# Bilinear interaction of 32 fields: one semaphore for each step in place of running counts, and full-height transposes of the fields

## The chip, the cores and the metric

The kernel runs on one core of a Trainium2 chip. The core has five engines with instruction streams of their own: TensorE (PE; its weight loads are listed apart as PEld), VectorE (DVE), ScalarE (ACT), GpSimd (POOL) and SyncE (SP), which here only issues transfers. 16 transfer (DMA) engines move data between the main memory and the core's own memory. An engine waits for another by a semaphore that has to reach a value. The metric is the device time of one execution in microseconds.

## The reference, cut to what matters

`r_feature_emb` holds 2048 samples of 32 fields of 64 numbers, `W` holds one 64x64 matrix for each of the 496 pairs of fields (i < j). All is float32.

```python
idx_i = jnp.asarray(PAIRS[:, 0])
idx_j = jnp.asarray(PAIRS[:, 1])
v_i = feature_emb[:, idx_i, :]
v_j = feature_emb[:, idx_j, :]
proj = jnp.einsum('bpd,ped->bpe', v_i, W)
return proj * v_j
```

The result has 2048 x 496 x 64 numbers, 260 MB; the inputs are 16.8 MB and 8.1 MB.

## The kernel before

**Tiles and steps.** The samples are cut into 16 tiles of 128 (`TILES`), one sample on each of the 128 partitions. Tiles are named by a pair (r, b): tile s = 2r + b. Tiles 0, 1, 14 and 15 are written out on TensorE and ACT (0 and 1 on VectorE and GpSimd); the others run in a loop over r with two tiles a pass, so that r is a register there. A tile is cut into 42 steps (`cut_steps`, `NS`): a step takes one field i and up to 16 fields j > i (the last two steps take several small i). A step's result goes into one of three pairs of accumulator banks (`proj`, `UNITS`), the even and odd halves of W in one bank each.

**Who does what in a step.** TensorE multiplies (`project`, line 270): two matmuls, one for each half of 64 rows, with the turned field `s_turned` as the loaded weights and `w_turned` moving. VectorE multiplies the bank pair with the fields j and writes into `out_chunk` (line 380). In every fourth step (`relief`, 10 of 42, in all tiles but the first) ACT copies the bank pair to `out_chunk` (line 317) and GpSimd multiplies there (line 350).

**Turning.** A matmul needs the fields with the embedding on the partitions. TensorE turns them by transposes into the bank pair `turned` (`turn_group`, line 245), 8 fields to a group (`TURNED`), 4 groups a tile, and ACT copies the group to `s_turned` (`keep_group`, line 309). The group for a later step, and group 0 of the next tile, is turned among the steps (`later_order`). In the first tile the 31 pieces of W are turned too (`turn_w`, line 230; `keep_w`, line 300) through the same bank pair, in the order of `first_order`. A group takes 16 transposes of 64x64 before: 8 fields, each in two halves of 64 samples.

**Storing.** A tile's 42 steps make 8 chunks (`CHUNKS`), each stored by one transfer that SP issues (line 208) when the chunk's last products are there. There are 4 chunk buffers (`OUT_RING`); before it writes into one again, VectorE or ACT waits for the store of 4 chunks ago (`wait_chunk_free`, semaphores `stored`). SP loads the next tile's fields at the start of a tile (line 203).

**Waiting.** Before, one semaphore counts all banks turned (`bank_turned`), one all banks copied (`bank_kept`), one all steps multiplied on TensorE (`proj_ready`), one all products of VectorE (`product_ready`) and one all copies of ACT (`relief_copied`). A wait names the running count that its event has, worked out by `group_event` and `products_before`. In the loop that count depends on r, and is made in a register ahead of the wait.

## Time and profile before

| | us |
|---|---|
| median of 3 runs | 700.74 (698.56 to 700.86) |
| the profiled execution | 701.89 |
| its span, first to last instruction | 698.6 |

| engine | busy us in the span | instructions |
|---|---|---|
| PE | 558.7 | 4216 |
| DVE | 471.0 | 586 |
| POOL | 283.1 | 158 |
| ACT | 214.0 | 246 |

The busy time of PE counts matmuls that wait in its pipeline, so it is an upper value. The page also shows the span in 40 equal slices; a digit in the DMA row is the mean busy share of the 16 transfer engines in tenths. The table of stretches gives the same for any stretch: busy time and number of instructions of each engine, the granted clock of TensorE, the share of the 16 transfer engines and what they moved. The share can pass 1.00 a little in short stretches. In the list of waits a line says which engine (and line of the kernel) stood idle until whom, the sum, how many times, and the longest.

### The profile page before, as it was taken

The page shows a single profiled execution, that of the slowest core. Times are in us where ns is not written, and L with a number is a line of the kernel's source. Part 1 is how long each engine was busy: PE and PEld are TensorE (multiplying, and loading weights), DVE is VectorE, ACT ScalarE, POOL GpSimd, SP SyncE. Part 2 cuts the span into 40 slices and gives each one's busy share as a digit, 9 for nine tenths or more (in the row PEclk, how much of TensorE's full clock was granted, in tenths as well). Part 3 has the DMA queues.
Part 4 walks back from the last instruction along what each step waited for, and adds up shares of the span by engine and source line. Part 5 has one row for each costly group of instructions (what it writes and reads, how often), then busy time and mean ns, then how long its engine had stood idle before and what let it go on. Part 6 is the DMA issues. An engine that isn't in the chain of part 4 may idle for free.

```text
span 698.6 us, 11478 instructions
## 1 busy us (share of the span) xinstructions
PE 558.7 (80%) x4216; PEld 310.6 (44%) x4216; DVE 471.0 (67%) x586; ACT 214.0 (31%) x246; POOL 283.1 (41%) x158
## 2 busy tenths in 40 slices
PE   5989896977869888796977969788696887869781
PEld 3445453534436344453534536344453534536351
DVE  2869775866757767575766857667485866757771
ACT  3443232322323323232322323223232322323220
POOL 0002544443443544444443444544344443444550
PEclk9999999999999999999998999999899999999995
DMA  9999999999999999999999999999999999999995
GB/s 321 414 417 382 406 428 432 433 420 429 423 418 412 387 430 413 431 425 394 429 395 432 388 413 426 414 427 388 427 410 384 431 427 428 392 417 426 413 420 230
DMA packets 25365, 285.25 MB, mean 408 GB/s; under 512 B 2816, under 2 KB 2816, under 8 KB 7040
## 3 DMA queue, kind: packets, MB, share of 16 engines
q1 hardware_dynamic: 23760, 282.08, 97.2%
q10 hardware_dynamic: 1584, 2.88, 1.1%
q8 instruction: 14, 0.23, 0.1%
q14 instruction: 7, 0.06, 0.0%
HBM read 24.90 MB, written 260.05 MB: 408 GB/s over the span
## 4 chain that ended last, share of the span: by engine, by line
issue 46%; POOL 36%; PE 8%; DMA 5%; ACT 1%; POOLq 1%; DVE 1%; SPq 0%; DVEq 0%; ACTq 0%
POOL out_chunk L350 36%; PE proj L270 6%; DMA out_dram<-out_chunk 4%; PE turned L230 2%; DMA w_stage<-w_dram 1%; ACT w_turned L300 1%; DVE out_chunk L380 1%; POOLq L347 1%; PE turned L245 1%; ACT s_turned L309 0%; ACT out_chunk L317 0%; SPq L213 0%; POOLq L359 0%; DVEq L121 0%; SPq L194 0%
## 5 line engine op out<-in xcount | busy, mean ns | idle before, releaser
L270 PE MATMUL proj<-w_turned,s_turned 64*128 64x320 f32 (+15 forms) x2944 | 528.6, 493 | 113.9 <-DVE out_chunk L380 78.1
L380 DVE TENSOR_TENSOR out_chunk<-proj,v 128x832 f32<-128x832 f32 (+11 forms) x586 | 471.0, 845 | 213.9 <-DMA out_dram<-out_chunk 118.4
L350 POOL TENSOR_TENSOR out_chunk<-out_chunk,v 128x640 f32<-128x640 f32 (+7 forms) x150 | 282.2, 1882 | 397.3 <-ACT out_chunk L317 397.3
L270 PEld LDWEIGHTS proj<-w_turned,s_turned 64*128 64x128 f32 x2944 | 264.6, 197 | 320.1 <-DVE out_chunk L380 144.2
L317 ACT COPY out_chunk<-proj 128x640 f32<-128x640 f32 (+7 forms) x150 | 135.8, 905 | 375.3 <-DMA out_dram<-out_chunk 201.4
L309 ACT COPY s_turned<-turned 128x1024 f32<-128x1024 f32 x64 | 65.1, 1018 | 66.7 <-PE turned L245 66.7
L245 PEld LDWEIGHTS turned<-identity,v 64*128 64x128 f32 x1024 | 43.4, 140 | 29.8 <-issue 24.8
L245 PE MATMUL turned<-identity,v 64*128 64x64 f32 x1024 | 43.3, 224 | 5.5 <-DMA v<-emb_dram 5.4
L300 ACT COPY w_turned<-turned 128x512 f32<-128x512 f32 x31 | 18.2, 587 | 22.8 <-PE turned L230 22.8
L230 PEld LDWEIGHTS turned<-identity,w_stage 64*128 64x128 f32 x248 | 12.0, 147 | 23.2 <-issue 21.9
L230 PE MATMUL turned<-identity,w_stage 64*128 64x64 f32 x248 | 15.0, 242 | 5.8 <-ACT s_turned L309 2.2
L309 ACT ACT_TABLE_LOAD x1 | 1.3, 1283 | 0.7 <-PEq L397 0.7
L341 POOL TENSOR_SCALAR_AFFINE_SELECT identity<-identity 128x128 f32<-128x128 f32 x1 | 0.3, 294 | 0.2 <-POOL identity L339 0.2
L339 POOL MEMSET identity<- 128x128 f32 x1 | 0.2, 205 | 0.3 <-POOLq L397 0.3
L344 POOL MEMSET v<- 128x64 f32 x2 | 0.2, 152 | 0.0
L397 POOL MEMSET const-float32-0.0<- 128x1 f32 x1 | 0.1, 99 | 0.2 <-issue 0.2
L397 POOL MEMSET const-bfloat16-1.0<- 128x1 bf16 x1 | 0.1, 102 | 0.0
L397 POOL MEMSET const-uint8-127<- 128x1 uint8 x1 | 0.1, 102 | 0.0
L397 POOL MEMSET const-float32-1.0<- 128x1 f32 x1 | 0.1, 99 | 0.0
## 6 DMA issues: line engine op xcount, KB each, us to landing
out_dram<-out_chunk SPq DMA_DIRECT2D x32, 2112.0 KB, 15.2
out_dram<-out_chunk SPq DMA_DIRECT2D x16, 2240.0 KB, 14.7
out_dram<-out_chunk SPq DMA_DIRECT2D x16, 2016.0 KB, 14.4
out_dram<-out_chunk SPq DMA_DIRECT2D x16, 1952.0 KB, 18.0
out_dram<-out_chunk SPq DMA_DIRECT2D x16, 1888.0 KB, 16.8
out_dram<-out_chunk SPq DMA_DIRECT2D x16, 1824.0 KB, 17.5
out_dram<-out_chunk SPq DMA_DIRECT2D x16, 1728.0 KB, 14.7
v<-emb_dram SPq DMA_DIRECT2D x15, 1024.0 KB, 17.2
```

Of the source, the lines that this page charges most:

```text
L230: last = pe.transpose(turned[:, half, m * HALF:(m + 1) * HALF], w_stage[rows, k % W_STAGES, cols(2 * m, 2)], identity[rows, rows])
L245: last = pe.transpose(turned[:, half, k * HALF:(k + 1) * HALF], v[b][batch, cols(g * TURNED + k, 2)], identity[batch, batch])
L270: last = pe.matmul(proj[:, t % UNITS, half, at * HD:(at + n) * HD], s_turned[rows, window // TURNED, window % TURNED, :], w_turned[rows, p ...
L300: nc.scalar.copy(kept, turned[:, :, 0:BANK // 2].rearrange("p h (m x) -> p h x m", x=HALF)).then_inc(bank_kept, 1)
L309: nc.scalar.copy(s_turned[:, g].rearrange("p k (h x) -> p h k x", h=2), turned[:].rearrange("p h (k x) -> p h k x", x=HALF)).then_inc(bank ...
L317: nc.scalar.copy(by_parity(out_chunk[:, chunk_of[t] % OUT_RING, in_chunk(t):in_chunk(t) + n * D]), proj[:, t % UNITS, :, 0:n * HD]).then_i ...
L339: nc.gpsimd.memset(identity[:], 0.0).then_inc(identity_cleared, 1)
L341: nc.gpsimd.affine_select(out=identity[:], in_=identity[:], compare_op=ALU.not_equal, fill=1.0, base=0, pattern=[[-1, P]], channel_multipl ...
L347: pool.wait_ge(relief_copied, products_before(r, b, t)[1] + 1)
L350: nc.gpsimd.tensor_tensor(chunk, chunk, v[b][:, padded(j, n)], ALU.mult).then_inc(relief_ready, 1)
L380: last = nc.vector.tensor_tensor(by_parity(out_chunk[:, c % OUT_RING, to:to + n * D]), proj[:, t % UNITS, :, at * HD:(at + n) * HD], by_pa ...
L397: nc = bacc.Bacc("TRN2", target_bir_lowering=False, num_devices=1)
```

## The change

Each step has semaphores of its own: `proj_ready[t]` and `unit_read[t]` for the 42 steps, `group_turned[g]` and `group_kept[g]` for the 4 groups, and `w_bank_turned` and `w_bank_kept` for the pieces of W. Each is raised once a tile, and is awaited at the tile's number (s + 1, or s for the tile before). Whoever read the bank pair of step t, VectorE or ACT, raises `unit_read[t]`. TensorE waits for a group only in the step that needs it first. A group is turned by 8 transposes of 128x128, four to a bank, and ACT copies it in straight order. The program's semaphores grow from 40 to 129.

```diff
@@ -140,11 +140,12 @@
-        bank_turned = sem("bank_turned")
-        bank_kept = sem("bank_kept")
-        proj_ready = sem("proj_ready")
-        product_ready = sem("product_ready")
-        relief_copied = sem("relief_copied")
+        w_bank_turned = sem("w_bank_turned")
+        w_bank_kept = sem("w_bank_kept")
+        group_turned = [sem(f"group_turned{g}") for g in range(NG)]
+        group_kept = [sem(f"group_kept{g}") for g in range(NG)]
+        proj_ready = [sem(f"proj_ready{t}") for t in range(NS)]
+        unit_read = [sem(f"unit_read{t}") for t in range(NS)]
...
@@ -201,10 +193,9 @@
-                    on_dve, on_pool = products_before(r, b, ts[-1] + 1)
-                    sp.wait_ge(product_ready, on_dve)
+                    sp.wait_ge(unit_read[max(t for t in ts if not relieved(r, b, t))], s + 1)
                     if any(relieved(r, b, t) for t in ts):
-                        sp.wait_ge(relief_ready, on_pool)
+                        sp.wait_ge(relief_ready, relieved_before(r, b, ts[-1] + 1))
...
@@ -223,42 +214,42 @@
             def turn_w(k):
                 pe.wait_ge(w_loaded[k % W_STAGES], 16 * (k // W_STAGES + 1))
-                pe.wait_ge(bank_kept, event_of[("w", k)])
+                if k > 0:
+                    pe.wait_ge(w_bank_kept, k)
+                g = max(g for kind, g in first_events[:event_of[("w", k)]] if kind == "v")
+                pe.wait_ge(group_kept[g % NG], 1 + g // NG)
...
                 for k in range(TURNED):
-                    for half in range(2):
-                        batch = slice(half * HALF, (half + 1) * HALF)
-                        last = pe.transpose(turned[:, half, k * HALF:(k + 1) * HALF],
-                                            v[b][batch, cols(g * TURNED + k, 2)], identity[batch, batch])
-                last.then_inc(bank_turned, 1)
+                    bank, at = k * P // BANK, k * P % BANK
+                    last = pe.transpose(turned[:, bank, at:at + P], v[b][:, cols(g * TURNED + k, 2)], identity[:])
+                last.then_inc(group_turned[g], 1)
...
-                kept = group_event(r, b, needs_group[t]) + 1
+                if t == 0 or needs_group[t] > needs_group[t - 1]:
+                    pe.wait_ge(group_kept[needs_group[t]], s + 1)
                 if is_first(r, b):
-                    kept = max(kept, event_of[("w", (first_pair[t] + sizes[t] - 1) // W_PAIRS)] + 1)
-                pe.wait_ge(bank_kept, kept)
-                if t >= UNITS or not is_first(r, b):
-                    user = (r, b, t - UNITS) if t >= UNITS else (*before(r, b), t - UNITS + NS)
-                    on_dve, on_pool = products_before(*user)
-                    if relieved(*user):
-                        pe.wait_ge(relief_copied, on_pool + 1)
-                    else:
-                        pe.wait_ge(product_ready, on_dve + 1)
+                    pe.wait_ge(w_bank_kept, needs_w[t])
+                if t >= UNITS:
+                    pe.wait_ge(unit_read[t - UNITS], s + 1)
+                elif not is_first(r, b):
+                    pe.wait_ge(unit_read[t - UNITS + NS], s)
...
@@ -295,27 +286,27 @@
             def keep_group(r, b, g):
                 s = 2 * r + b
-                act.wait_ge(bank_turned, group_event(r, b, g) + 1)
+                act.wait_ge(group_turned[g], s + 1)
                 if not is_first(r, b):
-                    act.wait_ge(proj_ready, (s - 1) * NS + done_with[g])
-                nc.scalar.copy(s_turned[:, g].rearrange("p k (h x) -> p h k x", h=2),
-                               turned[:].rearrange("p h (k x) -> p h k x", x=HALF)).then_inc(bank_kept, 1)
+                    act.wait_ge(proj_ready[done_with[g] - 1], s)
+                nc.scalar.copy(s_turned[:, g].rearrange("p k x -> p (k x)"),
+                               turned[:].rearrange("p h x -> p (h x)")).then_inc(group_kept[g], 1)
...
```

On TensorE, at the head of the loop over r (step 0 of an even tile, then group 1, then steps 1 and 2), the listing of the kernel before reads as follows; a semaphore name behind "waits" is what the row waits for:

```order
L288 ISA
L261 ISA [waits bank_kept]
L270 MATMUL proj<-w_turned,s_turned 128x512 [waits product_ready]
L270 MATMUL proj<-w_turned,s_turned 128x512
L245 MATMUL turned<-identity,v 128x64 x16
L261 REGISTER_ALU [waits bank_kept]
L270 MATMUL proj<-w_turned,s_turned 128x480 [waits product_ready]
```

The same place in the changed kernel, whose lines are numbered anew (L261 is the matmul of `project`, L240 the transpose of a group):

```order
L279 ISA
L261 MATMUL proj<-w_turned,s_turned 128x512 [waits unit_read39,group_kept0]
L261 MATMUL proj<-w_turned,s_turned 128x512
L240 MATMUL turned<-identity,v 128x128 x8
L261 MATMUL proj<-w_turned,s_turned 128x480 [waits unit_read40]
L261 MATMUL proj<-w_turned,s_turned 128x480
```

Nothing changed its place; the register rows and the waits for `bank_kept` ahead of each step are gone, and the group has 8 rows of 128 columns in place of 16 of 64.

On TensorE in the first tile, around the turning of group 1, the kernel before has:

```order
L270 MATMUL proj<-w_turned,s_turned 128x416 [waits product_ready,bank_kept]
L270 MATMUL proj<-w_turned,s_turned 128x416
L245 MATMUL turned<-identity,v 128x64 [waits bank_kept,v_first_loaded1]
L245 MATMUL turned<-identity,v 128x64 x15
L270 MATMUL proj<-w_turned,s_turned 128x416 [waits product_ready,bank_kept]
L270 MATMUL proj<-w_turned,s_turned 128x416
L230 MATMUL turned<-identity,w_stage 128x64 [waits bank_kept,w_loaded11]
```

And the changed kernel there (L224 turns a piece of W):

```order
L261 MATMUL proj<-w_turned,s_turned 128x416 [waits unit_read6,w_bank_kept]
L261 MATMUL proj<-w_turned,s_turned 128x416
L240 MATMUL turned<-identity,v 128x128 [waits w_bank_kept,group_kept0,v_first_loaded1]
L240 MATMUL turned<-identity,v 128x128 x7
L261 MATMUL proj<-w_turned,s_turned 128x416 [waits unit_read7,w_bank_kept]
L261 MATMUL proj<-w_turned,s_turned 128x416
L224 MATMUL turned<-identity,w_stage 128x64 [waits group_kept1,w_bank_kept,w_loaded11]
```

The sequence is the same; the one count of copied banks has become two semaphores, and the full-height transposes stand between matmuls that work on half the height.

On ACT in the loop, from the relief of step 0 over group 1 to the relief of step 4, the kernel before has:

```order
L317 COPY out_chunk<-proj 128x2x512 [waits proj_ready]
L306 ISA
L308 ISA [waits bank_turned]
L309 COPY s_turned<-turned 128x2x8x64 [waits proj_ready]
L315 REGISTER_ALU [waits stored1]
L317 COPY out_chunk<-proj 128x2x480 [waits proj_ready]
```

The changed kernel has on ACT at that place (L308 is the relief's copy, L300 the group's):

```order
L308 COPY out_chunk<-proj 128x2x512 [waits proj_ready0]
L300 COPY s_turned<-turned 128x1024 [waits proj_ready30,group_turned1]
L308 COPY out_chunk<-proj 128x2x480 [waits proj_ready4,stored1]
```

The copies keep their order, and the rows that made the counts are gone.

## Rows read from the trace of the kernel before

**Rows 1.** The page: slices, queues (packets, MB, share of 16 engines), totals.

```profile
DMA  9999999999999999999999999999999999999995
DMA packets 25365, 285.25 MB, mean 408 GB/s; under 512 B 2816, under 2 KB 2816, under 8 KB 7040
q8 instruction: 14, 0.23, 0.1%
HBM read 24.90 MB, written 260.05 MB: 408 GB/s over the span
```

**Rows 2.** Stretches of 42 us in the middle, and the end.

```profile
core 0: us, PE busy (x) PEld busy (x) DVE busy (x) ACT busy (x) POOL busy (x), PEclk, DMA share, GB/s
...
146.00:188.00 42.00, 33.40 (x248) 18.27 (x248) 28.59 (x36) 12.61 (x14) 18.80 (x10) 0.96 1.01 428
...
314.00:356.00 42.00, 33.80 (x252) 18.47 (x248) 28.73 (x36) 12.77 (x14) 18.80 (x10) 0.96 1.00 413
...
482.00:524.00 42.00, 33.95 (x246) 19.28 (x248) 28.88 (x36) 12.72 (x14) 18.82 (x10) 0.92 0.97 402
```

**Rows 3.** Stretches of 1 us at the end, the same columns.

```profile
690.00:691.00 1.00, 0.00 (x0) 0.00 (x0) 0.00 (x0) 0.00 (x0) 0.00 (x0) 0.50 0.67 281
691.00:692.00 1.00, 0.00 (x0) 0.00 (x0) 0.00 (x0) 0.00 (x0) 0.00 (x0) 0.50 0.10 45
...
693.00:694.00 1.00, 0.00 (x0) 0.00 (x0) 0.00 (x0) 0.00 (x0) 0.00 (x0) 0.50 0.08 34
...
697.00:698.00 1.00, 0.00 (x0) 0.00 (x0) 0.00 (x0) 0.00 (x0) 0.00 (x0) 0.50 0.04 17
```

**Rows 4.** Timeline from 683.5 on: start, us, engine, line, operation.

```profile
683.90 1.02 DVE L380 TENSOR_TENSOR out_chunk<-proj,v 128x256 f32<-128x256 f32 x4 [0.59 <-PE proj L270]
684.95 0.33 SPq L208 DMA_DIRECT2D out_dram<-out_chunk  x1
```

**Rows 5.** The page: issues of the most frequent store: count, size, us to landing.

```profile
out_dram<-out_chunk SPq DMA_DIRECT2D x32, 2112.0 KB, 15.2
```

**Rows 6.** Waits from 314 to 356 us: sum, times, longest.

```profile
ACT out_chunk L317 <- DMA out_dram<-out_chunk: 14.4, 4, 4.3
PEld proj L270 <- DVE out_chunk L380: 12.4, 16, 3.9
...
DVE out_chunk L380 <- DMA out_dram<-out_chunk: 8.7, 5, 3.3
...
PE proj L270 <- DVE out_chunk L380: 5.6, 3, 3.3
```

**Rows 7.** Groups from 314 to 356 us: busy us, mean ns, idle before.

```profile
L270 PE MATMUL proj<-w_turned,s_turned 64*128 64x448 f32 (+15 forms) x188 | 33.3, 493 | 8.2 <-DVE out_chunk L380 5.6 <-ACT out_chunk L317 2.5
...
L309 ACT COPY s_turned<-turned 128x1024 f32<-128x1024 f32 x4 | 4.1, 1017 | 3.9 <-PE turned L245 3.9
...
L245 PE MATMUL turned<-identity,v 64*128 64x64 f32 x64 | 2.6, 222 | 0.0
```

**Rows 8.** Timeline: groups and a store in the first tile, and a group in steady work.

```profile
5.38 1.12 PE L245 MATMUL turned<-identity,v 64*128 64x64 f32 x16 [5.38 <-DMA v<-emb_dram]
...
24.11 0.71 PE L245 MATMUL turned<-identity,v 64*128 64x64 f32 x16
...
52.70 9.72 SPq L208 DMA_DIRECT2D out_dram<-out_chunk  x3
...
341.04 0.66 PE L245 MATMUL turned<-identity,v 64*128 64x64 f32 x16
```

**Rows 9.** Stretches of 2 us in the first tile, columns as in rows 2.

```profile
50.00:52.00 2.00, 1.96 (x23) 1.15 (x24) 1.04 (x2) 0.83 (x2) 0.00 (x0) 1.00 0.91 387
52.00:54.00 2.00, 2.00 (x26) 1.21 (x24) 1.87 (x2) 1.11 (x2) 0.00 (x0) 1.00 0.53 222
```

**Rows 10.** Waits of the whole run, the one with no releaser in the profile.

```profile
PEld proj L270 <- issue: 94.9, 322, 3.8
```

More of the change, by code:

```diff
@@ L66, in bilinear_interaction @@
     relief = [t for t in range(NS) if t % RELIEF_EVERY == 0 and len(steps[t]) == 1]
-    ND, NR = NS - len(relief), len(relief)
+    NR = len(relief)
     NG = F // TURNED
@@ L166, in order, with relieved_before @@
                     if not (last and kind == "v" and n == NG)]
-        def group_event(r, b, g):
-            if is_first(r, b):
-                return event_of[("v", g)]
-            return (2 * r + b) * NG + NW + g
         def relieved(r, b, t):
             return t in relief and not is_first(r, b)
-        def products_before(r, b, t):
-            if is_first(r, b):
-                return t, 0
-            on_pool = sum(n < t for n in relief)
-            return (2 * r + b) * ND + NR + t - on_pool, (2 * r + b - 1) * NR + on_pool
+        def relieved_before(r, b, t):
+            return (2 * r + b - 1) * NR + sum(n < t for n in relief)
         def wait_chunk_free(eng, r, b, c):
@@ L231, in turn_w @@
                                             w_stage[rows, k % W_STAGES, cols(2 * m, 2)], identity[rows, rows])
-                last.then_inc(bank_turned, 1)
+                last.then_inc(w_bank_turned, 1)
             def turn_group(r, b, g):
@@ L272, in project @@
                                          w_turned[rows, pair * HD:(pair + n) * HD], start=True, stop=True)
-                last.then_inc(proj_ready, 1)
+                last.then_inc(proj_ready[t], 1)
             def super_tile(r, b, last=False):
@@ L297, in keep_w @@
             def keep_w(k):
-                act.wait_ge(bank_turned, event_of[("w", k)] + 1)
+                act.wait_ge(w_bank_turned, k + 1)
                 kept = w_turned[:, k * BANK:(k + 1) * BANK].rearrange("p (h x m) -> p h x m", h=2, m=W_ROWS // 2)
-                nc.scalar.copy(kept, turned[:, :, 0:BANK // 2].rearrange("p h (m x) -> p h x m", x=HALF)).then_inc(bank_kept, 1)
+                nc.scalar.copy(kept, turned[:, :, 0:BANK // 2].rearrange("p h (m x) -> p h x m", x=HALF)).then_inc(w_bank_kept, 1)
                 if k + W_STAGES < NW:
@@ L346, in multiply @@
             def multiply(r, b, t):
-                pool.wait_ge(relief_copied, products_before(r, b, t)[1] + 1)
+                pool.wait_ge(unit_read[t], 2 * r + b + 1)
                 (_, j, n, _), = steps[t]
@@ L376, in super_tile @@
                             dve.wait_ge(v_first_loaded[k], 16)
-                    dve.wait_ge(proj_ready, s * NS + t + 1)
+                    dve.wait_ge(proj_ready[t], s + 1)
                     for _, j, n, at in steps[t]:
@@ L382, in super_tile @@
                                                        by_parity(v[b][:, padded(j, n)]), ALU.mult)
-                    last.then_inc(product_ready, 1)
+                    last.then_inc(unit_read[t], 1)
             super_tile(0, 0)
```

11 lines of the change are left out of this document (6 added, 5 removed).

## The prediction

> **What bounds the kernel now.** I read first the page's slices and transfer totals [rows 1], then the busy time per stretch of one tile's length [rows 2], then the last microseconds [rows 3, 4], and only then the waits. The reader is to see three things.
>
> First, the transfers never stop. The DMA line is 9 in every slice but the last, 260.05 MB of the 285 MB moved are the result, and the mean is 408 GB/s over the whole span [rows 1]. In a middle stretch of 42 us the transfer engines are busy for 1.00 of it at 413 GB/s, while TensorE is busy for 33.80 us, VectorE for 28.73 and GpSimd for 18.80 [rows 2]. Only the transfers are full.
>
> Second, the computing engines wait for the transfers and not the other way round. In that stretch ACT waits 14.4 us and VectorE 8.7 us for a stored chunk, and TensorE's waits for VectorE (12.4 in the weight loads, 5.6 in the matmuls) stand behind those [rows 6]. A store of 2112 KB takes about 5.05 us at the 428 GB/s of the best stretch (2.163 MB / 428 GB/s), yet its median from issue to landing is 15.2 us [rows 2, 5]. So when a store is issued some 10 us of earlier work is still queued ahead of it, two stores deep, and a chunk that is ready a few us sooner only waits longer.
>
> Third, the end. The last product is done and the last store issued at 684.95 [rows 4]. All engines stay busy until about 690.7, and from 691 to 697.7 the share is 0.04 to 0.10, which is about one engine of 16 [rows 3]. One transfer engine finishes some 6.7 us after the other 15. Of the 12.7 us between the last issue and its end only 5.05 are that store; 7.7 us are backlog. The time is set by how much that late engine has to move and at which pace, and the change alters no transfer's bytes, shape or queue.
>
> **The change part by part.**
>
> *Waits.* The running counts are replaced by one semaphore for each step, awaited at s+1. The order listing shows what that does: inside the loop each step loses the register instruction that made its count, on TensorE, VectorE, ACT and GpSimd alike, and TensorE loses the wait for `bank_kept` before most steps. Nothing is awaited that was not awaited before: the steps, their order on each engine and the releasing instructions are the same. The gaps that this can take away are bounded by "issue" ahead of the weight loads, 94.9 us in 322 places in the whole run [rows 10], about 5.9 us a tile at most. What is late next if all of it goes is VectorE's read of a unit, and behind it the stored chunk: VectorE would wait 8.7 us plus what TensorE gained, and the store would go out into the same queue. Worth 0 on the path. If that cover were gone (no DMA backlog) it would be worth up to 94.9 us, which is why the backlog carries this forecast.
>
> *Transposes.* 64 a tile of 64x64 become 32 of 128x128. The 16 of a group take 0.66 us in the steady stretch (64 take 2.6 us busy) and 0.71 in the first tile, where the very first takes 1.12 [rows 7, 8]. The trace has no full-height one. Lower bound: half the number at the same 0.66/16 = 41 ns each, 0.33 us a group. Upper bound: if the two halves ran beside each other, the columns passed one after the other double from 512 to 1024, 1.32 us. I take no difference, since 16x64 and 8x128 are the same number of columns and the 16 follow each other at 41 ns. In the steady tiles four groups then cost between -1.3 and +2.6 us of TensorE a tile, against 8.2 us in which TensorE waits there for VectorE and ACT [rows 7]: 0 on the path at either end.
>
> The Trainium skill, "TensorEngine Tiling (Array Packing)", Key Properties, says that tiles work independently of each other but that changing the tiling mode drains TensorE. The kernel before works in half-height rows throughout, so no row here shows such a drain, and by that rule each group would now pay two. It speaks against this change.
>
> As a mechanism of this kernel, two drains of at most one matmul's mean of 493 ns [rows 7] put a group at 1.32 + 0.99 = 2.3 us, 1.64 more than now. Four a tile are 6.6 us, still under the 8.2. So it decides only where TensorE has no idle time, in the first tile (a rival, below).
>
> *ACT's copy of a group* is read and written in straight order in place of halves. It is 1024 columns as before, 1017 ns a copy [rows 7], four a tile on an engine that waits 14.4 us for chunks: 0 on the path in both directions.
>
> *First tile.* Here the production is what is late: at 52 to 54 us the transfers' share falls to 0.53 and the store that refills the queue goes out at 52.70 [rows 8, 9]. Dry time is 2 x 0.47 = 0.94 us there and 0.18 before it. Three groups are turned ahead of that store, those at 5.38 and 24.11 among them [rows 8]. If each is 0.33 us shorter, about 1 us of it is won; if equal, nothing; if longer, it is lost. It counts fully only if the late engine was dry too. I take -0.5 us, the middle between 0 and the 1 us.
>
> *Sum* against the profiled execution: 701.9 + 0 (waits) + 0 (transposes in steady tiles) + 0 (copies) - 0.5 (first tile) = 701.4. Its own time of 701.89 stands 1.15 above the median of 700.74, so on the median's scale 700.2 us.
>
> **The rivals.**
>
> *Fewer instruction fetches.* The queue named "instruction" carries 14 packets in 0.23 MB, 16 KB each [rows 1]; at one engine's share of 428 GB/s (26.75) each is 0.61 us, 8.6 us in all. That is about the lateness of the late engine. If they all lie on it, a program about a quarter shorter on TensorE (1,102 instructions as built in place of 1,483: half the transposes, and 2 in place of 86 register instructions in the loop) saves a quarter: 2.1 us, 698.6. Against: the rows do not say on which engine these packets ran, and each computing engine fetches its own program.
>
> The Trainium skill, "Runtime: NRT & Kernel Launch", Instruction fetch mechanics, says that the sequencer fetches 16 KiB blocks over a queue of its own and that crossing a block is mostly hidden. The packet size agrees; by that rule this rival is worth nothing.
>
> *The late engine is cured.* If whatever slows it comes from what the change removes, the end moves to where the 15 others stop: 6.5 us earlier, 694.2. For: it is the only idle transfer time left of that size. Against: its queue gets the same transfers, and nothing in the rows ties it to semaphores.
>
> *The first tile starves the queue (slower).* Groups take 2.3 us in place of 0.7, three of them ahead of the store at 52.70, so that store and all behind it come 3 x 1.64 = 4.9 us later, with the queue already dry there: 700.7 + 4.9 = 705.6. It decides from about 1.2 us more a group (3.5 us in all) on. For: no full-height transpose among half-height matmuls was seen. Against: it needs the upper bound, two whole drains, and the late engine dry at 52 us, though that one has the longest backlog at the end [rows 3].
>
> *The change moves more than it says.* The listing shows the same steps in the same order, so I give this nothing of its own.
>
> **How the numbers follow.** Forecast (nothing on the path moves) 0.78, fetches 0.09, late engine cured 0.06, first tile starved 0.07. A measurement of this kernel tells no change from about 0.5%, 3.5 us. The forecast lies within it; the fetch rival mostly does (0.08 within, 0.01 faster); the cured engine is faster; the starved tile is slower but for 0.01. Faster 0.07, same 0.87, slower 0.06. The predicted time is the forecast's, 700.2. The range runs from 697.5, about 1 us under the fetch rival, to 702.5, the forecast with the runs' spread of 2.3 us on top (698.56 to 700.86) and a part of the starved tile. The bounds of the transposes lie inside it.
>
> **What would show it.** If I am right: the transfers' share stays about 1.00 in the middle at 402 to 428 GB/s [rows 2], TensorE's "issue" before the loads falls, its waits for VectorE grow by the same, VectorE's wait for stored chunks is as long or longer, and the last six us belong to one transfer engine. A group of 8 transposes between 0.33 and 1.32 us bears the middle term out. Wrong: a dry stretch of several us at 50 to 60 us (starved tile), a tail that is gone (cured engine), or a span shorter by about two us with fewer packets on the instruction queue (fetches).

## The result: 5 us faster, with the transfers still full

The changed kernel takes 694.92 us (median of 7 runs, 693.18 to 695.51) beside 700.0 of the kernel before (median of 7 runs); the ratio is 0.9928, 95% interval 0.9910 to 0.9946. The prediction was 700.2 with a range from 697.5 to 702.5, so the time lies below it.

The page of the changed kernel, in the lines that answer to [rows 1], with the first line of the page (span and number of instruction records) ahead:

```profile
span 693.7 us, 9362 instructions
DMA  8998999999999999999999999999999999999995
DMA packets 25362, 285.21 MB, mean 411 GB/s; under 512 B 2816, under 2 KB 2816, under 8 KB 7040
q8 instruction: 12, 0.20, 0.1%
HBM read 24.90 MB, written 260.05 MB: 411 GB/s over the span
```

The bytes are the same and the transfers still never pause, but the mean over the span is 411 GB/s in place of 408. The page of before begins like this:

```profile
span 698.6 us, 11478 instructions
```

So 2,116 instruction records are gone, 18% of them. That line is the one that matters below, and the prediction did not use it.

Two stretches of the middle and five of the tail of the changed kernel, columns as in [rows 2]:

```profile
314.00:356.00 42.00, 37.35 (x224) 19.95 (x222) 29.44 (x38) 12.78 (x14) 19.29 (x11) 0.96 1.00 415
482.00:524.00 42.00, 36.84 (x218) 19.83 (x216) 28.84 (x37) 12.79 (x14) 18.75 (x11) 0.96 1.00 413
...
684.00:686.00 2.00, 0.00 (x0) 0.00 (x0) 0.00 (x0) 0.00 (x0) 0.00 (x0) 0.50 0.70 298
686.00:688.00 2.00, 0.00 (x0) 0.00 (x0) 0.00 (x0) 0.00 (x0) 0.00 (x0) 0.50 0.11 46
688.00:690.00 2.00, 0.00 (x0) 0.00 (x0) 0.00 (x0) 0.00 (x0) 0.00 (x0) 0.50 0.06 25
690.00:692.00 2.00, 0.00 (x0) 0.00 (x0) 0.00 (x0) 0.00 (x0) 0.00 (x0) 0.50 0.06 25
692.00:694.00 2.00, 0.00 (x0) 0.00 (x0) 0.00 (x0) 0.00 (x0) 0.00 (x0) 0.50 0.02 8
```

The tail of [rows 3] is still there: from 686 to about 692.8 the share is about one engine of 16. It only begins 5 us earlier. The stretch from 482 to 524, which had 0.97 and 402 GB/s before [rows 2], is now full. The last store goes out at 678.65, 6.3 us earlier than before [rows 4]:

```profile
678.65 0.33 SPq L199 DMA_DIRECT2D out_dram<-out_chunk  x1
```

Waits from 314 to 356 us, answering to [rows 6]:

```profile
PEld proj L261 <- DVE out_chunk L371: 9.9, 13, 3.1
ACT out_chunk L308 <- DMA out_dram<-out_chunk: 9.6, 3, 3.2
...
DVE out_chunk L371 <- DMA out_dram<-out_chunk: 5.1, 3, 2.6
```

ACT and VectorE wait less for a stored chunk (14.4 and 8.7 before). Over the whole run, before:

```profile
ACT out_chunk L317 <- DMA out_dram<-out_chunk: 201.4, 60, 4.4
...
DVE out_chunk L380 <- DMA out_dram<-out_chunk: 118.4, 70, 3.3
```

and after, with the line that answers to [rows 10] between the two:

```profile
ACT out_chunk L308 <- DMA out_dram<-out_chunk: 169.3, 52, 3.8
...
PEld proj L261 <- issue: 88.5, 399, 1.4
...
DVE out_chunk L371 <- DMA out_dram<-out_chunk: 84.2, 64, 3.1
```

It is tempting to read this as stores that land sooner. The runs below speak against it. The new semaphores alone make the kernel faster and leave these waits as long as before (first two lines); the run that adds idle waits to the changed kernel loses the gain and keeps the short waits (last two lines):

```profile
ACT out_chunk L310 <- DMA out_dram<-out_chunk: 212.3, 64, 4.4
DVE out_chunk L373 <- DMA out_dram<-out_chunk: 120.8, 79, 3.3
...
ACT out_chunk L309 <- DMA out_dram<-out_chunk: 159.1, 49, 3.9
DVE out_chunk L374 <- DMA out_dram<-out_chunk: 84.2, 59, 2.8
```

The short waits go with the full-height transposes, and the gain does not show in them. A likely reason, which no run tests, is that products which come later find their chunk free.

The transposes cost more and not less. Groups from 314 to 356 us and groups in the timeline, answering to [rows 7] and [rows 8]:

```profile
L261 PE MATMUL proj<-w_turned,s_turned 64*128 64x448 f32 (+15 forms) x192 | 34.6, 498 | 4.7 <-DVE out_chunk L371 3.9 <-ACT out_chunk L308 0.5
...
L240 PE MATMUL turned<-identity,v 128*128 128x128 f32 x32 | 4.4, 279 | 0.0
```

```profile
6.07 1.94 PE L240 MATMUL turned<-identity,v 128*128 128x128 f32 x8 [6.07 <-DMA v<-emb_dram]
...
53.59 1.09 PE L240 MATMUL turned<-identity,v 128*128 128x128 f32 x8
...
53.83 0.33 SPq L199 DMA_DIRECT2D out_dram<-out_chunk  x1
```

A group takes 1.09 us where it took 0.66, so TensorE works 1.7 us more a tile. Ahead of a group's weight loads its idle time with no releaser grew too, in the whole run, before and after:

```profile
PEld turned L245 <- issue: 24.8, 82, 5.4
...
PEld turned L240 <- issue: 45.5, 64, 6.0
```

The store that refills the queue in the first tile goes out at 53.83 instead of 52.70, and the transfers are dry a little longer around it. The stretches are one of before and two of after:

```profile
54.00:56.00 2.00, 2.00 (x16) 1.05 (x15) 1.95 (x3) 0.26 (x1) 0.00 (x0) 1.00 1.04 437
...
52.00:54.00 2.00, 2.00 (x20) 0.99 (x17) 1.44 (x2) 0.82 (x2) 0.00 (x0) 1.00 0.56 234
54.00:56.00 2.00, 2.00 (x15) 1.31 (x15) 1.24 (x2) 1.01 (x1) 0.00 (x0) 1.00 0.75 320
```

By TensorE alone this kernel should be a little slower.

### The profile page after: what moved, and what is told of

Its sections match the earlier page's. It is cut to its first block, busy times and chain, and to the rows that moved or that the text cites. A ratio compares the mean times of both kernels' runs of the same rounds, so it can differ in the third digit from the quotient of the medians.

```text
span 693.7 us, 9362 instructions
## 1 busy us (share of the span) xinstructions
PE 593.6 (86%) x3704; PEld 320.1 (46%) x3704; DVE 469.2 (68%) x586; ACT 215.6 (31%) x246; POOL 282.8 (41%) x158
## 4 chain that ended last, share of the span: by engine, by line
DMA 47%; PE 37%; DVE 9%; ACT 3%; POOL 1%; issue 1%; DVEq 0%; ACTq 0%; SPq 0%
DMA out_dram<-out_chunk 46%; PE proj L261 29%; DVE out_chunk L371 9%; PE turned L240 6%; PE turned L224 2%; ACT out_chunk L308 2%; POOL out_chunk L341 1%; ACT s_turned L300 1%; DMA v<-emb_dram 1%; DVEq L121 0%; SPq L186 0%; ACTq L322 0%; ACTq L179 0%; SPq L198 0%; DVEq L368 0%
## 5 line engine op out<-in xcount | busy, mean ns | idle before, releaser
L261 PE MATMUL proj<-w_turned,s_turned 64*128 64x320 f32 (+15 forms) x2944 | 523.4, 489 | 73.4 <-DVE out_chunk L371 53.7
L261 PEld LDWEIGHTS proj<-w_turned,s_turned 64*128 64x128 f32 x2944 | 255.6, 193 | 290.0 <-DVE out_chunk L371 135.9
L308 ACT COPY out_chunk<-proj 128x640 f32<-128x640 f32 (+7 forms) x150 | 134.3, 895 | 351.3 <-PE proj L261 181.9
L300 ACT COPY s_turned<-turned 128x1024 f32<-128x1024 f32 x64 | 64.8, 1013 | 85.3 <-PE turned L240 84.2
L240 PEld LDWEIGHTS turned<-identity,v 128*128 128x128 f32 x512 | 55.7, 142 | 45.5 <-issue 45.5
L240 PE MATMUL turned<-identity,v 128*128 128x128 f32 x512 | 71.1, 283 | 6.2 <-DMA v<-emb_dram 6.1
L224 PEld LDWEIGHTS turned<-identity,w_stage 64*128 64x128 f32 x248 | 12.2, 149 | 21.6 <-issue 21.6
L224 PE MATMUL turned<-identity,w_stage 64*128 64x64 f32 x248 | 15.1, 242 | 4.2 <-ACT s_turned L300 1.9
```

What stands on the lines that cost most here:

```text
L224: last = pe.transpose(turned[:, half, m * HALF:(m + 1) * HALF], w_stage[rows, k % W_STAGES, cols(2 * m, 2)], identity[rows, rows])
L240: last = pe.transpose(turned[:, bank, at:at + P], v[b][:, cols(g * TURNED + k, 2)], identity[:])
L261: last = pe.matmul(proj[:, t % UNITS, half, at * HD:(at + n) * HD], s_turned[rows, window // TURNED, window % TURNED, :], w_turned[rows, p ...
L300: nc.scalar.copy(s_turned[:, g].rearrange("p k x -> p (k x)"), turned[:].rearrange("p h x -> p (h x)")).then_inc(group_kept[g], 1)
L308: nc.scalar.copy(by_parity(out_chunk[:, chunk_of[t] % OUT_RING, in_chunk(t):in_chunk(t) + n * D]), proj[:, t % UNITS, :, 0:n * HD]).then_i ...
```

## The experiments

The late engine's pace was what the prediction took as given. Theory A: every instruction that the core executes costs one of the 16 transfer engines some 2.4 ns (5.08 us for 2,116 records), that engine is the late one, and the ring of four chunks makes the others wait for it. "Row" below is one record of the trace, as counted in the page's first line. The runs of one set were made on the same chip, except that the very last was made on another than the two before it. The kernel before ran each time among them (median 700.47 in the first set, 700.82 in the second, 700.77 in the third, 699.09 in the fourth, 699.11 and 700.5 for the last runs).

**First set: the parts of the change apart, its rows given back, its work taken away.** The kernel before with the full-height transposes only (and ACT's copy in straight order, which goes with them):

```diff
-                    for half in range(2):
-                        batch = slice(half * HALF, (half + 1) * HALF)
-                        last = pe.transpose(turned[:, half, k * HALF:(k + 1) * HALF],
-                                            v[b][batch, cols(g * TURNED + k, 2)], identity[batch, batch])
+                    bank, at = k * P // BANK, k * P % BANK
+                    last = pe.transpose(turned[:, bank, at:at + P], v[b][:, cols(g * TURNED + k, 2)], identity[:])
```

> The kernel before with the 32 full-height transposes a tile (and ACT's straight copy) alone; the counting semaphores stay. Theory A, the late transfer engine is slowed by every instruction that the cores execute (9,362 rows in the trace of the changed kernel against 11,478, and 4.9 us less: 2.3 ns a row): 1,024 fewer rows (512 matmuls, 512 weight loads), so about 2.4 us faster, 697.6. Rival B, the register instructions and waits did it: no change, 700.0. Rival C, the transposes did it: all of it, about 695.

Measured: 697.7 us (697.06 to 698.6), ratio 0.9968 (0.9954 to 0.9982). The changed kernel with that same piece and ACT's copy turned back, so the semaphores only:

```diff
-                    bank, at = k * P // BANK, k * P % BANK
-                    last = pe.transpose(turned[:, bank, at:at + P], v[b][:, cols(g * TURNED + k, 2)], identity[:])
+                    for half in range(2):
+                        batch = slice(half * HALF, (half + 1) * HALF)
...
```

> The changed kernel with the 64 half-height transposes of before: the new semaphores alone. Theory A: about 1,090 fewer rows than the kernel before (register instructions, mostly), so about 2.5 us faster, 697.5. Rival B: all of it, about 695. Rival C: no change, 700.0.

Measured: 698.33 us (695.11 to 700.74), ratio 0.9975 (0.9952 to 0.9997). Each part has about half the gain. Transposes that take longer on TensorE make the kernel faster, so it is not the work they do. The changed kernel with idle waits that are always met, 27 ahead of each of 150 multiplications, of which two make one row:

```diff
             def multiply(r, b, t):
+                for _ in range(27):
+                    pool.wait_ge(identity_ready, 1)
                 pool.wait_ge(unit_read[t], 2 * r + b + 1)
```

> The changed kernel with 2,086 more instructions that do nothing on GpSimd (waits on a semaphore that was raised long ago, about 14 ahead of each of its 150 multiplications), so that it executes as many rows as the kernel before. GpSimd is idle for more than half of a tile. Theory A: the late engine is as late as before and the gain is gone, about 699.7. Rivals B (register instructions) and C (transposes): as the changed kernel, about 695.

Measured: 699.85 us (697.87 to 701.24), ratio 0.9998. GpSimd stands idle for more than half the span, and yet the whole gain is gone, at 2,093 more rows. First lines of these three pages:

```profile
span 695.3 us, 10454 instructions
```

```profile
span 694.2 us, 10386 instructions
```

```profile
span 696.7 us, 11455 instructions
...
q14 instruction: 40, 0.33, 0.1%
```

The changed kernel with the computing of tiles 1 to 15 left out, so that it stores what the buffers hold, SP keeping three stores in flight:

```diff
+                    ago = CHUNKS * s + c - (OUT_RING - 1)
+                    sp.wait_ge(stored[ago % OUT_RING], 16 * (ago // OUT_RING + 1))
-                    sp.wait_ge(unit_read[max(t for t in ts if not relieved(r, b, t))], s + 1)
...
-            with pe.Fori(1, TILES // 2 - 1) as r:
-                super_tile(r, 0)
-                super_tile(r, 1)
```

> The changed kernel with the computing of tiles 1 to 15 left out: SP loads the fields and stores the chunk buffers as they are, three stores in flight, so the transfers are the same in number, size and order and the computing engines stand still after the first tile. Theory A: no late engine, the 16 end together within 1 us, about 684. Rival D, that transfer engine is slower by itself: still one engine alone for the last 5 to 6 us, about 690 or more.

Measured: 694.46 us (690.05 to 697.18), not 684. With 1,304 rows one engine was still 7 us late, so something besides rows makes an engine late, and 8,058 rows fewer than in the changed kernel did not make the time any shorter.

**Second set: rows or instruction fetches, and the loads.** In the run with waits the long loop had made the instruction queue q14 grow from 6 packets to 40. Here about as many waits are shared between GpSimd (15 a multiply) and ACT (9 a copy), in loops that stay short:

```diff
+                for _ in range(9):
+                    act.wait_ge(identity_ready, 1)
                 act.wait_ge(group_turned[g], s + 1)
...
+                for _ in range(9):
+                    act.wait_ge(identity_ready, 1)
                 act.wait_ge(proj_ready[t], 2 * r + b + 1)
...
             def multiply(r, b, t):
+                for _ in range(15):
+                    pool.wait_ge(identity_ready, 1)
```

> The changed kernel with about 2,050 waits that do nothing, now shared out between GpSimd (8 ahead of a multiplication) and ACT (4 ahead of a copy), so that no loop's program grows as long as in the run with more waits on GpSimd alone, where the packets on the second instruction queue rose from 6 to 40. Theory A, the late transfer engine pays for every executed instruction, about 2.3 ns: about 699.7, and the instruction packets stay near 18. Rival F, in that run it was the fetching of the longer loop: as the changed kernel, 694.9.

Measured: 700.01 us (699.22 to 701.41). The reverse, TensorE's loop written out, so more code to fetch at the same rows:

```diff
-            with pe.Fori(1, TILES // 2 - 1) as r:
+            for r in range(1, TILES // 2 - 1):
```

> The changed kernel with TensorE's loop over tiles 2 to 13 written out: the same instructions are executed (some 30 register and branch instructions fewer), but the program is some 5,000 instructions longer, so about 20 more packets of 16 KB on TensorE's instruction queue. Theory A: no change, 694.9. Rival F: each such packet holds a transfer engine for about 1.3 us, 26 us in all or 1.6 on each engine, more if they fall on the late one: 696.5 to 699.

Measured: 695.04 us (694.89 to 695.34). The pages, waits first:

```profile
span 698.1 us, 11421 instructions
...
q14 instruction: 10, 0.08, 0.0%
```

```profile
span 693.3 us, 9331 instructions
...
q8 instruction: 29, 0.48, 0.2%
```

17 more 16 KB fetches cost nothing that can be measured; 2,090 more rows with 4 more small ones cost 5 us. The fetch rival falls. Then the stores alone without the loads of tiles 2 to 15:

```diff
-                    if c == 0 and s < TILES - 1:
-                        if s > 1:
-                            sp.wait_ge(v_loaded[(s + 1) % 2], 16 * (s // 2))
-                        sp.dma_start(v[(s + 1) % 2][:, padded(0, F)], emb_rows[s + 1]).then_inc(v_loaded[(s + 1) % 2], 16)
```

> The kernel that only stores after the first tile, now without the loads of the fields of tiles 2 to 15 too. In the run with them one engine still ended 7 us late, with few instructions executed; its packets were late around the loads. Theory L, that lateness comes from the loads standing among the stores: the 16 engines end within 1 us of each other, 14 loads fewer at 2.5 us each and what they delay, so about 640. Rival D, one engine is slow by itself: it still ends 6 to 7 us after the others, about 650.

Measured: 643.76 us (643.27 to 644.25, 2 runs). All engines end together:

```profile
638.00:640.00 2.00, 0.00 (x0) 0.00 (x0) 0.00 (x0) 0.00 (x0) 0.00 (x0) 0.50 0.95 406
640.00:642.00 2.00, 0.00 (x0) 0.00 (x0) 0.00 (x0) 0.00 (x0) 0.00 (x0) 0.50 0.00 0
```

The 16 engines do not drift apart without the loads, so with few rows it is the loads that make the late engine. And the full changed kernel with its loads issued by ACT after its first copy of a tile, on the other queue:

```diff
-                    if c == (1 if is_first(r, b) else 0) and not last:
+                    if is_first(r, b) and c == 1:
                         sp.dma_start(v[1 - b][:, padded(0, F)], emb_rows[s + 1]).then_inc(v_loaded[1 - b], 16)
...
+                        if n == 0 and not last:
+                            load_fields(r, b)
```

> The changed kernel with the fields of tiles 2 to 15 loaded from ACT's queue, after its first copy of a tile, in place of SP's queue at the head of the tile (ACT's loop is written out for it). Theory L, loads in one queue with the stores hold up the stores around them: the two queues share an engine packet by packet, the stores go on beside a waiting load, and it is 2 to 8 us faster than the changed kernel, 687 to 693. Rival: the loads cost the same wherever they are queued, 694.9.

Measured: 693.21 us (692.4 to 693.48).

**Third set: rows without loads, twice the dose, controls.** The full changed kernel without the loads of tiles 2 to 15, which computes with the fields of tiles 0 and 1 again:

```diff
-                    if c == (1 if is_first(r, b) else 0) and not last:
+                    if is_first(r, b) and c == 1:
...
-                if turn_after.get(t) == NG and not last_tile:
+                if turn_after.get(t) == NG and is_first(r, b):
```

> The changed kernel without the loads of tiles 2 to 15 (the fields of tiles 0 and 1 are used again; everything is still computed and stored, some 9,350 instruction rows). The same stores without loads and with 1,289 rows took 643.8 us, and there all transfer engines ended together. Theory A (each executed instruction costs one transfer engine about 2.3 ns, loads or not): 8,060 more rows x 2.3 ns = 18.5 us, so one engine ends up to 18 us after the others and the time is 655 to 662 us. Rival L (one engine is late only because of the loads among the stores): 643 to 646 us, the engines end together. Rival C (without loads TensorE, busy 37.4 of 42 us a tile, becomes the bound): also over 650 us, but then the transfers' share falls below 1.00 in the middle stretches on all engines, and the tail is short.

Measured: 660.0 us (659.89 to 660.24). There are no loads, which made an engine late above, and the same stores take 16.2 us longer with 8,053 more rows (and with the computing). One late engine is plain in its page and stretches:

```profile
span 658.1 us, 9342 instructions
```

```profile
482.00:524.00 42.00, 37.67 (x244) 20.52 (x241) 31.19 (x41) 13.70 (x16) 20.27 (x11) 1.00 0.97 411
...
648.00:650.00 2.00, 0.00 (x0) 0.00 (x0) 0.00 (x0) 0.00 (x0) 0.00 (x0) 0.50 0.72 306
650.00:652.00 2.00, 0.00 (x0) 0.00 (x0) 0.00 (x0) 0.00 (x0) 0.00 (x0) 0.50 0.10 45
...
656.00:658.00 2.00, 0.00 (x0) 0.00 (x0) 0.00 (x0) 0.00 (x0) 0.00 (x0) 0.50 0.02 8
```

Some 7 us of the 16 stand in the tail. The rest was paid earlier: the share from 482 to 524 us is 0.97, and from 314 to 356 us it is stored chunks that ACT waits for most, not TensorE, which speaks against rival C as the long tail does:

```profile
ACT out_chunk L308 <- DMA out_dram<-out_chunk: 15.9, 5, 3.8
```

That is how one engine's lateness can reach all 16: a chunk is free only when its last part has landed. Twice the waits:

```diff
-                for _ in range(15):
+                for _ in range(30):
                     pool.wait_ge(identity_ready, 1)
...
-                for _ in range(9):
+                for _ in range(18):
                     act.wait_ge(identity_ready, 1)
```

> The changed kernel with twice the idle waits of the run that shared them between GpSimd and ACT: some 4,100 more instruction rows than the changed kernel, loops still short. Theory A (2.3 to 2.5 ns a row on one transfer engine, in proportion): 694.9 + 4,100 x 2.45 ns = 704 to 705.5 us, and the last engine ends 11 us or more after the others unless the ring of four chunks holds the others back. Rival S (the cost is a step, not a slope: any extra waits put the program back to the time before): 699.5 to 701 us, as with half as many.

Measured: 705.61 us (705.08 to 705.66) at 13,545 rows. A slope, no step: 11.4 us over the control for 4,183 rows, and slower than before. GpSimd's loop did grow long here (q14 has 45 packets), so this run does not exclude fetches by itself. Beside it ran the changed kernel itself and the version with the loads on ACT's queue, without further edits:

> The changed kernel itself, as the control for the kernel beside it: 694.5 to 695.5 us by every theory.

Measured: 694.19 us (693.51 to 695.81).

> The version with the loads on ACT's queue, beside the changed kernel on the same chip. If its 693.21 us was a gain: 692.5 to 693.7 us and 1 to 2 us under the changed kernel's time of the same session. If it was the session: the same time as the changed kernel, within 0.7 us.

Measured: 693.03 us (691.67 to 693.63), 1.16 under the control, the ranges overlapping by 0.12 us. It is the fastest whole version in both sessions, by little.

**Fourth set: what lies below.** To get rows down with the rest in place, tiles 1 to 15 did only the matmuls of one half of the rows, with the loads on SP and on ACT:

```diff
-                    for half in range(2):
+                    for half in range(2 if is_first(r, b) else 1):
```

> The changed kernel in which tiles 1 to 15 do only the matmuls of the even half of the rows (1,440 matmuls with their weight loads left out, some 2,880 instruction rows of 9,362; all transfers, waits, copies and products stay). Theory A alone (2.3 to 2.5 ns a row, in proportion, down to where the other 15 engines end at 685): 694.2 - 6.9 = 687.3 us. Rival D (below the changed kernel the late engine is held by what the loads do, not by rows): 692.5 to 695 us, one engine still 5 to 7 us late.

> As the kernel with half the matmuls, and the loads on ACT's queue instead of SP's. Theory A alone: 693.0 - 6.9 = 686.1 us. Rival D in the form that the loads hold one engine wherever they are issued: 691 to 693 us. Rival Q (it is SP's queue that makes an engine late, since loads and stores share it): 685 to 688 us here, and 692.5 to 695 us in the kernel with half the matmuls and the loads on SP.

Measured: 988.35 and 972.5 us. The experiment failed, since TensorE, busy for 98% of the span, became the bound. TensorE's busy tenths and granted clock in the first of the two:

```profile
PE   7999999999999999999999999999999999999996
...
PEclk9996555555555555555555555555555555555555
```

From the fifth slice on the granted clock is 0.5, the 1.2 GHz level, with TensorE busy all the time and its matmuls on 64 of the 128 rows only. It says nothing on rows. The third kernel of the set did answer, the stores alone with the loads on ACT's queue:

```diff
+                act.wait_ge(stored[0], 16 * (s * CHUNKS // OUT_RING + 1))
+                act.dma_start(v[(s + 1) % 2][:, padded(0, F)], emb_rows[s + 1]).then_inc(v_loaded[(s + 1) % 2], 16)
```

> The stores alone (tiles 1 to 15 are not computed, 1,300 instruction rows) with the loads issued on ACT's queue, each when the second store round of its tile has begun to land. With the loads on SP it took 694.46 us with one engine some 7 us late; without loads 643.8 us with all together. Rival Q (the shared queue makes the engine late): 684 to 688 us, the engines end together. Rival D (the loads hold one engine wherever they are issued): 690 to 695 us.

Measured: 678.51 us (676.95 to 680.59), 16 us under the same transfers with the loads on SP, and below what either rival expected. So most of the lateness in the stores-alone run came from loads that share the stores' queue (each load is also issued a little later here, which was not tested apart), and on another queue the stage below the changed kernel lies at 678.5. An estimate says that little is left to gain there: the 14 loads are 14.7 MB, 34.3 us at 428 GB/s, and this run takes 34.8 us more than the one without them. One engine still ends 3 to 4 us late.

**Last runs: rows with no computing at all.** On that 678.5 us base, idle waits after the landing of every store (17 on GpSimd and on VectorE):

```diff
+            for s in range(1, TILES):
+                for c in range(CHUNKS):
+                    pool.wait_ge(stored[c % OUT_RING], 16 * ((CHUNKS * s + c) // OUT_RING))
+                    for _ in range(17):
+                        pool.wait_ge(identity_ready, 1)
```

> The stores alone with the loads on ACT's queue (tiles 1 to 15 not computed) plus 4,320 idle waits shared between GpSimd and VectorE, 36 after the landing of every store: some 5,640 instruction rows, no other work beside the transfers. Without the waits it took 678.51 us; the full program with the loads on ACT and 9,327 rows takes 693.0, which is 14.5 us for 8,010 rows, 1.81 ns a row. Theory A (the rows, whoever executes them and whatever they are): 678.5 + 4,320 x 1.81 = 686.3 us, up to 687.2 at 2.0 ns a row, one engine some 10 us late. Rival W (it is the computing, its memory traffic or its semaphores' signals, and not the rows): 677 to 680 us.

Measured: 681.11 us (679.43 to 681.75). Two such waits make one record (the earlier runs with waits were sized by that, this one was not), so 2,162 rows were added and not 4,320; the dose was half of what was meant. Its 1.2 ns a row is below theory A, but 2.6 us is little against the spread of both runs, whose ranges overlap. The same waits with the loads on SP:

> The stores alone with the loads on SP, as in the first such run (694.46 us), plus the same 4,320 idle waits, 5,620 instruction rows. Theory M (loads in the stores' queue make one engine late, rows make one late, and only the larger counts, which is the floor that the changed kernel sits on): 692 to 696 us, unchanged. Theory S (the two add up on one engine): 694.5 + 4,320 x 1.81 = 702 us, which is later than the full changed kernel with 9,362 rows.

Measured: 689.29 us (686.98 to 694.47), beside 694.46 (690.05 to 697.18) without the waits in another session. This is below both expectations. There is no sign that the two kinds of lateness add; why it came out below is open, within the wide spread of both. With the dose put right, and TensorE waiting too:

```diff
-                    for _ in range(17):
+                    for _ in range(43):
                         pool.wait_ge(identity_ready, 1)
...
+                        pe.wait_ge(identity_ready, 1)
```

> The stores alone with the loads on ACT's queue (tiles 1 to 15 not computed), plus idle waits on TensorE, GpSimd and VectorE after the landing of every store. Two such waits make one instruction row here (the run with 4,320 of them had 2,162 more rows, not 4,320, and took 681.1 us), so the waits are chosen to give about 7,920 more rows: 9,240 in all, as many as the full program with the loads on ACT (9,327 rows, 693.0 us). Theory A (rows alone make one engine late, whatever they do): 691 to 694.5 us, one engine the last by several us. Slope of the run with 2,162 rows (1.2 ns a row): 688 us. Rival W (it is not the rows but what they do, the computing and its memory traffic): 680 to 684 us.

Measured: 692.94 us (691.74 to 693.49). As many rows as the full program and none of its computing give the full program's time, 693.03. Its instruction queues carry 53 packets more than without the waits; the loop written out had 17 more at 0.1 us. Page and tail:

```profile
span 691.0 us, 9240 instructions
```

```profile
680.00:682.00 2.00, 0.00 (x0) 0.00 (x0) 0.00 (x0) 0.00 (x0) 0.00 (x0) 0.50 0.99 422
682.00:684.00 2.00, 0.00 (x0) 0.00 (x0) 0.00 (x0) 0.00 (x0) 0.00 (x0) 0.50 0.13 55
...
688.00:690.00 2.00, 0.00 (x0) 0.00 (x0) 0.00 (x0) 0.00 (x0) 0.00 (x0) 0.50 0.06 25
```

The pairs that differ mainly in rows (medians; rows from the pages of the profiled executions; a star where the two ran in different sets):

| from -> to | rows | us | ns a row |
|---|---|---|---|
| before -> changed | -2,116 | -5.08 | 2.4 |
| before -> transposes only | -1,024 | -2.77 | 2.7 |
| before -> semaphores only | -1,092 | -2.14 | 2.0 |
| changed -> waits on GpSimd * | +2,093 | +4.93 | 2.4 |
| loop written out -> waits in short loops | +2,090 | +4.97 | 2.4 |
| changed (control) -> twice the waits | +4,183 | +11.42 | 2.7 |
| stores, no loads -> full, no loads * | +8,053 | +16.24 | 2.0 |
| stores, loads on ACT -> with 17 waits * | +2,162 | +2.60 | 1.2 |
| stores, loads on ACT -> with 43 waits * | +7,923 | +14.43 | 1.8 |
| stores, loads on SP -> with 17 waits * | +2,162 | -5.17 | -2.4 |
| stores, loads on SP -> full changed * | +8,058 | +0.46 | 0.1 |

The last two do not fit one price for each row: with few rows and the loads in the stores' queue the time is 689 to 695 us whatever the rows, and only above the changed kernel's 9,362 do more of them show there. So with the loads where they are, it is not shown that rows below 9,362 would bring anything.

The packet records of the trace agree. Of 16,384 store packets before, 912 are 20 to 200 ns longer than the median of their size, 35.8 us in sum; after it is 696 and 24.5 us, with the waits in short loops 985 and 34.5 us. The trace does not name the engine of a packet, but within one store the packets can be strung together by their times. Of the long packets some 500 (20 us) stand on the engine that ends its part last before, some 430 (14 us) after, some 590 (20 us) with the waits, against about 1 us on each other engine. In the stores with the loads on ACT that sum goes from 2 us to 16 us with the 43 waits, beside 14.4 us of time.

The same stringing shows the ring at work. Before, the late engine ends its part of a store 1.9 us behind the middle one at 55 us of the span, 4.8 at 136 and 6.5 at 189; from then on it stays between 5.4 and 7.9 to the end. After the change it is 1.5 at 140 us and 5.8 at 260. That fits a ring that lets one engine fall some 8 us behind and then makes the others wait for it: lateness beyond that does not lengthen the tail, it slows all 16.

## Why the prediction was wrong

**What bounds the kernel** was right: the transfers, and the one late engine sets the end. The step that failed is the inference after it, "the time is set by how much that late engine has to move and at which pace, and the change alters no transfer's bytes, shape or queue". The bytes are unaltered, the pace is not. It depends on how many instructions the core executes (and, in these runs, records), and the change removes 18% of them.

**Waits**, taken at 0: worth -2.14 us alone, by 1,092 rows. "Issue" ahead of the loads fell, as foreseen, from 94.9 to 88.5 us [rows 10], and bought nothing: with the idle waits it is as low (88.0) and the gain is gone. What was to follow, longer waits of TensorE for VectorE and of VectorE for chunks, did not come in the changed kernel, where both fell [rows 6]; with the semaphores alone the wait for chunks was as long as before, as foreseen.

**Transposes**, taken at 0: the bound of 0.33 to 1.32 us a group holds (1.09), the middle value does not, though 8 of 128 and 16 of 64 are equally many columns, and TensorE's time was off the path as said. Alone they are worth -2.77 us, again by their rows, 1,024 fewer. The Trainium skill, "TensorEngine Tiling (Array Packing)", Key Properties, would add a drain at each change of mode. 1.09 us lies below the 1.32 that the columns alone could take, and the longer "issue" ahead of the group's loads is 0.32 us a group; together that is 0.75 us more a group where the prediction's two drains made 1.64. So no drain of the assumed size shows; a smaller one is not excluded.

**First tile**, taken at -0.5 us: wrong in sign. The first store goes out 1.4 us and the refilling one 1.1 us later, 0.7 of which is the first load, which the first group waits for, landing later (6.07 beside 5.38 [rows 8]). From 50 to 56 us the transfers are dry for about 1.46 us where it was 1.12 [rows 9]. A few tenths did not decide.

**The cured engine**, given 0.06, has the right number (694.2) and half of the right mechanism. Its words against it, "nothing in the rows ties it to semaphores", were true of the rows that were read; the count of instructions on the page's first line was not among them. The engine is not cured, only faster: the tail is as long as before. Its price was read off the tail, and that matched by chance, for the tail is still there and lateness is paid along the whole run through the ring. **Fetches**, given 0.09, are refuted by the written-out loop, 17 more of them at 0.1 us of difference. (One such packet takes 0.95 us in the trace, not the 0.61 that the prediction worked out.) The loop's 0.1 us agrees with the Trainium skill, "Runtime: NRT & Kernel Launch", Instruction fetch mechanics, by which crossing a block is mostly hidden.

**What stays open.** Every run here is a recorded one, with a span and a clock, so no run tells whether executing an instruction or recording it costs the transfer engine. At the late engine's share of 428 GB/s (26.75 GB/s) 2.4 ns is the time of 64 bytes, an estimate that fits a small write for each row but shows none. The Trainium skill, "NOTIFIC — the notification-queue block", section 10 (Constraints, capacities, measured rates), says that emitting a trace record costs the computing engine no cycles. No run here shows that, and the section says nothing of what a record costs a transfer engine. If it is the recording, an unrecorded execution would gain less from the change. Open too is whether the row cost differs between a low dose and a high one, and how loads and rows share an engine.

## What to carry to other kernels

When the transfers are full and one of their engines ends late, ask what slows that engine before taking its pace as fixed; the number of executed instructions is one such thing (in recorded executions, at least), and idle waits on an idle engine measure it in one run. Compare the instruction counts of two kernels even where every removed instruction is off the critical path. A ring of buffers spreads one engine's lateness over all, so its price is not read off the tail alone.

## What was unexpected of the hardware

- Idle waits on engines with time to spare cost 1.2 to 2.7 ns a record of a kernel bound by its transfers, except in the run whose loads alone made an engine late (689.29 us with them, 694.46 without).
- A 1 MB load a tile in the stores' queue made the stores alone take 694.46 us; on ACT's queue 678.51, without it 643.76. In the full kernel the same move gave only 1.2 us; there some 9,200 rows by themselves give 692.94.
- 8 transposes of 128x128 take 1.09 us where 16 of 64x64 take 0.66.
- With matmuls on the same 64 of 128 rows only, TensorE was busy for 98% of the span and its granted clock was 0.5 from the fifth slice on; a kernel with half the matmuls took 988 us.
